# Kernel "conditioned residual, depth 2": the TensorE program of a 256-step recurrence written as a loop of one 16-step block

## What was changed

TensorE's part after the lead-in is one loop over n of a 16-step block (`pe.Fori`), in place of 256 written-out steps. All blocks have 16 steps. The buffers that TensorE touches in the loop lie at fixed places (two halves of `slots4`, one `x_now`, one `conv`, one `state` and `y`, `x1` and the recurrence banks by halves of 8 steps, one `h` of 16 steps). The waits in the loop are on values worked out from n. Columns are ordered by batch half, then step, then batch, so that conv, projections and drive read dense columns; the projections write PSUM with a stride; `outputs` works on 8 steps, with 64 columns a call in place of 128. The other engines' programs stay written out, with their schedules changed to the new halves; the dummy pieces that the last rounds of the loop do are released by extra increments.

```diff
--- before.py
+++ after.py
@@ -16,89 +16,34 @@
...
-PITCH = T * B + 64
-
-
-LENGTHS = [8, 8] + [16] * 15
-STARTS = [sum(LENGTHS[:n]) for n in range(len(LENGTHS))]
-BLOCKS = len(LENGTHS)
-
-GROUPS = [2, 4, 4, 3] + [2] * (BLOCKS - 4)
-EARLY = 5
-EARLY_COLS = sum(LENGTHS[:EARLY]) * B
-SLOT_HALO = 4 * B
-SLOT_COLS = SLOT_HALO + 2 * 16 * B
-SLOTS = 3
-RING = 4
-CONV_RING = 3
+
+
+
+STEPS = 16
+BLOCKS = T // STEPS
+HALVES = 2 * BLOCKS
+COLS = STEPS * B
+HCOLS = COLS // 2
+JCOLS = STEPS * BH
+
+GROUPS = [4, 4, 3] + [2] * (BLOCKS - 3)
+EARLY = 3
+SLOT = JCOLS + 4 * BH
+OUT_RING = 4
...
-
-def build(nc, xp, x4, vec, Wps, Wo, Wx, Wh, out):
+def build(nc, xb, x4, x4_first, vec, Wps, Wo, Wx, Wh, out):
...
         bp2 = sb("bp2", [P, 2])
 
-        x_sb = sb("x_sb", [P, 2, T * B])
-        early4 = sb("early4", [P, 2 * TILES, EARLY_COLS])
-        slots4 = sb("slots4", [P, SLOTS, 2 * TILES, SLOT_COLS])
-        conv = sb("conv", [P, CONV_RING, 2, 16 * B])
+        x_sb = sb("x_sb", [P, 2, 2, T * BH])
+        x_now = sb("x_now", [P, 2, 2, JCOLS])
+        early4 = sb("early4", [P, 2, TILES, 2, EARLY * JCOLS])
+        slots4 = sb("slots4", [P, 2, TILES, 2, SLOT])
+        conv_acc = sb("conv_acc", [P, 2, 2, JCOLS])
+        conv = sb("conv", [P, 2, 2, JCOLS])
         z_abs = sb("z_abs", [P, P])
...
-        h = sb("h", [P, RING, 2, 16 * B])
+        state = sb("state", [P, BH, STEPS + 1])
+        y = sb("y", [P, STEPS, BH])
+        x1 = sb("x1", [P, 2, 2, HCOLS])
+        h = sb("h", [P, 2, STEPS, B])
+        out_sb = sb("out_sb", [P, OUT_RING, 2, HCOLS])
...
+            def load_early(n, k):
+                sp.dma_start(early4[:, k, :, :, n * JCOLS:(n + 1) * JCOLS],
+                             x4_first[n, :, k].rearrange("p (c j n) -> p c j n", c=TILES, j=2)).then_inc(early_in[n][k], 16)
+
+            def load_slot(n, k):
+
+                if n > EARLY:
+                    sp.wait_ge(conv_summed[k], n)
+                sp.dma_start(slots4[:, k, :, :, :].rearrange("p c j n -> p (c j n)"), x4[n, :, k]).then_inc(slot_in[k], 16)
+
+            def load_x(n):
+                sp.dma_start(x_sb[:, :, :, n * JCOLS:(n + 1) * JCOLS],
+                             xb[n].rearrange("p (k j n) -> p k j n", k=2, j=2)).then_inc(x_in[n], 16)
+
+            def load_x_now(n):
+
+                if n > 2:
+                    sp.wait_ge(z_ready, n)
+                sp.dma_start(x_now[:, :, :, :].rearrange("p k j n -> p (k j n)"), xb[n]).then_inc(x_now_in, 16)
+
+            def store(i):
+
+                sp.wait_ge(out_ready, i + 1)
+                sp.dma_start(out[i], out_sb[:, i % OUT_RING, :, :].rearrange("p k n -> p (k n)")
+                             ).then_inc(stored[i % OUT_RING], 16)
+
+            load_early(0, 0)
...
+            for n in range(BLOCKS):
+                if n >= 1:
+                    store(2 * n - 1)
+                if n + 4 < BLOCKS:
+                    load_slot(n + 4, 0)
+                    load_slot(n + 4, 1)
+                if n + 4 == BLOCKS:
                     for k in range(2):
-                        sp.wait_ge(conv_summed[k], EARLY + 2 * (v - SLOTS) + 2)
-                sp.dma_start(slots4[:, v % SLOTS, :, :], x4[:, :, first:first + SLOT_COLS]).then_inc(slot_in[v % SLOTS], 16)
-
-            def load_x(n):
-                c = cols_of(n)
-                sp.dma_start(x_sb[:, :, c], xp[:, c].rearrange("(k p) n -> p k n", p=P)
-                             ).then_inc(x_in[n], 16)
-
-            def store(n, c):
-
-                sp.wait_ge(out_ready, parts_before(n) + c // PIECE + 1)
-                first = STARTS[n] * B + c
-                sp.dma_start(out[:, first:first + PIECE].rearrange("(k p) n -> p k n", p=P),
-                             x1[:, n % RING, :, c:c + PIECE]).then_inc(stored[n % RING], 16)
-
...
             def step(n, s, m):
 
-                g = STARTS[n] + s
-                act.wait_ge(mm_ready[m], 1 + g + 1 if m == 0 else g + 1)
-                if s == 0 and m == 0 and n >= RING:
-                    act.wait_ge(out_ready, parts_before(n - RING + 1))
-                cols = slice(s * B, (s + 1) * B)
-                nc.scalar.activation(h[:, n % RING, m, cols], rec_ps[n % 2][m][:, cols], ACT.Tanh).then_inc(h_ready[m], 1)
+                act.wait_ge(mm_ready[m], STEPS * n + s + 1)
+                if s % 8 == 0 and m == 0 and n >= 1:
+                    act.wait_ge(out_ready, 2 * n - 1 + s // 8)
+                src = rec_ps[s // 8][m][:, 0:HCOLS].rearrange("p (j t b) -> p j t b", j=2, t=8)[:, :, s % 8, :]
+                nc.scalar.activation(h[:, m, s, :].rearrange("p (j b) -> p j b", j=2), src, ACT.Tanh).then_inc(h_ready[m], 1)
 
             for n in range(BLOCKS):
...
+            def conv_piece(src, g, k, j, lo, groups):
+
+                for q in range(TILES):
+                    last = nc.tensor.matmul(conv_ps[k][q * Q:(q + 1) * Q, j, lo:], diag[:, g, k * TILES + q, :],
+                                            src(q), start=g == 0, stop=g == groups - 1, skip_group_check=True)
                 return last
 
...
+            def conv_early(n, k):
+
+                pe.wait_ge(early_in[n][k], 16)
+                if k == 0:
+                    pe.wait_ge(diag_ready, 2)
+                if n:
+                    pe.wait_ge(conv_ready[k], n)
+                for j in range(2):
+                    for g in range(GROUPS[n]):
+                        first = n * JCOLS - 4 * BH * g
+                        lo = max(0, -first)
+                        last = conv_piece(lambda q: early4[:, k, q, j, first + lo:first + JCOLS], g, k, j, lo, GROUPS[n])
+                last.then_inc(conv_summed[k], 1)
+
+            def conv_looped(k, i):
+
+                j, g = i // 2, i % 2
+                first = 4 * BH * (1 - g)
+                last = conv_piece(lambda q: slots4[:, k, q, j, first:first + JCOLS], g, k, j, 0, 2)
+                if i == 3:
+                    last.then_inc(conv_summed[k], 1)
+
+            def project(f, k):
+
                 for c in range(TILES):
                     at = f * N + c % 2 * Q
...
+                    nc.tensor.matmul(z_ps[c * Q:(c + 1) * Q, f * P:(f + 1) * P].rearrange("p (b t) -> p t b", b=BH),
+                                     Wps_sb[:, k, at:at + Q], conv[:, k, c // 2, :].rearrange("p (t b) -> p t b", b=BH),
+                                     start=k == 0, stop=k == 1, skip_group_check=True)
+
+            def inputs(src, k):
+
                 for c in range(TILES):
                     at = 2 * N + c % 2 * Q
...
+                    last = nc.tensor.matmul(z_ps[c * Q:(c + 1) * Q, 2 * P:3 * P].rearrange("p (b t) -> p t b", b=BH),
+                                            Wps_sb[:, k, at:at + Q], src[:, k, c // 2, :].rearrange("p (t b) -> p t b", b=BH),
+                                            start=k == 0, stop=k == 1, skip_group_check=True)
                 if k == 1:
                     last.then_inc(z_ready, 1)
 
...
+            def outputs(part):
+
+                to = x1_ps[:, part * COLS:(part + 1) * COLS].rearrange("p (m j n) -> p m j n", m=2, j=2)
+                src = y[:, part * 8:part * 8 + 8, :].rearrange("p t b -> p (t b)")
+                for m in range(2):
+                    for j in range(2):
+                        for c in range(TILES):
+                            at = m * P + c * Q
+                            last = nc.tensor.matmul(to[c * Q:(c + 1) * Q, m, j, :], Wo_sb[:, j, at:at + Q], src,
+                                                    start=True, stop=True, skip_group_check=True)
+                last.then_inc(output_ready, 1)
+
+            def drive(part, i):
+
+                m, k = i // 2, i % 2
                 for q in range(TILES):
                     at = m * P + q * Q
...
+                    nc.tensor.matmul(rec_ps[part][m][q * Q:(q + 1) * Q, 0:HCOLS], Wx_sb[:, k, at:at + Q],
+                                     x1[:, part, k, :], start=False, stop=False, skip_group_check=True)
+
+            def step(s, m, k):
+
+                to = rec_ps[s // 8][m][:, 0:HCOLS].rearrange("p (j t b) -> p j t b", j=2, t=8)[:, :, s % 8, :]
+                before = h[:, k, (s - 1) % STEPS, :].rearrange("p (j b) -> p j b", j=2)
+                for q in range(TILES):
+                    at = m * P + q * Q
+                    last = nc.tensor.matmul(to[q * Q:(q + 1) * Q], Wh_sb[:, k, at:at + Q], before,
+                                            start=False, stop=k == 1, skip_group_check=True)
+                if k == 1:
                     last.then_inc(mm_ready[m], 1)
 
             pe.wait_ge(cleared, 1)
...
+            for i in range(16):
+                last = nc.tensor.matmul(rec_ps[i // 2 % 2][i % 2][:, 0:HCOLS], zeros[:, :], zeros[:, :],
+                                        start=True, stop=True, skip_group_check=True)
+            last.then_inc(warmed, 1)
             pe.wait_ge(Wps_in, 16)
             pe.wait_ge(params_in, 16)
...
```

(143 more changed lines are left out.)

520 lines of the change are left out of this document (199 added, 321 removed).

## The program it belongs to

```python
# layer 0: causal conv with 16 taps given by cond_1024, then a diagonal scan over N = 64 states
conv = conv_b + sum(x_pad[:, k:k + L, :] * conv_w[k, 0] for k in range(16))
proj = conv @ Wp + bp
B_t = jax.nn.softplus(proj[..., :N])
C_t = jnp.tanh(proj[..., N:])
u = x @ Ws + bs
decay = 1.0 + dt * A
state = decay * state + dt * b_t * u_t          # per step
x1 = x + (c_t * state) @ Wo + bo

# layer 1: a dense recurrence, h0 = cond_1024
xW = jnp.einsum('ntd,dh->nth', x1, Wx) + b
h_next = jnp.tanh(h_prev @ Wh + xw_t)           # per step, 256 steps in order
x2 = x1 + hs
```

## The kernel as it stood

| what | value |
|---|---|
| time, median of 3 | 374.5 us (374.31 to 376.27) |
| the profiled execution: own time / span | 375.43 us / 373.6 us |
| TensorE matmul (PE) | 267.2 us busy, 72%, 11784 records |
| TensorE weight load (PEld) | 221.5 us busy, 59%, 11784 records |
| VectorE (DVE) | 154.3 us busy, 41%, 409 records |
| ScalarE (ACT) | 137.6 us busy, 37%, 693 records |
| GpSimd (POOL) | 28.6 us busy, 8%, 61 records |
| granted TensorE clock, mean | 0.909 of full speed |
| DMA | 29.23 MB moved, 78 GB/s in the mean |

### One profiled run, no edit

The page is one execution under the profiler, slowest core; times in us unless marked ns, Lnnn a source line. Parts: engine busy times, 40 slices in busy tenths (PEclk is TensorE's granted clock), DMA queues, the critical chain, the costliest instruction groups (busy, mean ns, idle before and its releaser), DMA issues.

```text
span 373.6 us, 25116 instructions
## 1 busy us (share of the span) xinstructions
PE 267.2 (72%) x11784; PEld 221.5 (59%) x11784; DVE 154.3 (41%) x409; ACT 137.6 (37%) x693; POOL 28.6 (8%) x61
## 2 busy tenths in 40 slices
PE   8759694878747777577776586586858677877765
PEld 7748583667636555466665465475746565655554
DVE  3430563726461637317263552807355272513000
ACT  3322413242514435143342434234343434444232
POOL 1000010000100100000010000001000000000010
PEclk9988996598998999689998999989999999898875
DMA  8990008000090003600045000820000000000001
GB/s 221 348 376 31 19 17 313 18 19 4 5 338 22 19 4 101 245 18 20 4 142 204 18 19 4 287 74 18 19 4 19 18 19 18 19 18 19 19 18 32
DMA packets 25607, 29.23 MB, mean 78 GB/s; under 512 B 1184, under 2 KB 19104, under 8 KB 25504
## 3 DMA queue, kind: packets, MB, share of 16 engines
q1 hardware_dynamic: 24768, 26.74, 21.7%
q10 hardware_dynamic: 736, 0.89, 0.8%
HBM read 23.43 MB, written 4.19 MB: 74 GB/s over the span
## 4 chain that ended last, share of the span: by engine, by line
PE 67%; issue 26%; ACT 3%; DMA 2%; SPq 1%; DVE 0%; POOLq 0%
PE psum L545 29%; PE psum L527 9%; PE psum L456 8%; PE psum L513 8%; PE psum L473 8%; PE psum L484 4%; DMA early<-in_x 2%; ACT h L390 2%; SPq L230 1%; ACT z_sq L340 0%; SPq L218 0%; ACT psum L353 0%; POOLq L103 0%; DVE conv L730 0%; DVE x L706 0%
## 5 line engine op out<-in xcount | busy, mean ns | idle before, releaser
L545 PE MATMUL psum<-h,Wh_sb 128*32 128x16 f32 x8160 | 151.5, 191 | 75.0 <-issue 68.5
L545 PEld LDWEIGHTS psum<-h,Wh_sb 128*32 128x32 f32 x8160 | 137.8, 118 | 104.5 <-issue 74.5
L390 ACT ACTIVATE h<-psum 128x16 f32<-128x16 f32 x512 | 89.3, 184 | 215.8 <-PE psum L545 207.6
L730 DVE SCALAR_TENSOR_TENSOR conv<-x_sb,params,conv 128x256 f32<-128x256 f32 x188 | 88.4, 511 | 0.0
L527 PE MATMUL psum<-x,Wx_sb 128*32 128x128 f32 x1024 | 56.2, 285 | 7.8 <-issue 7.3
L456 PE MATMUL psum<-slots,diag 128*32 128x128 f32 x768 | 45.0, 286 | 4.9 <-issue 4.3
L651 DVE SCALAR_TENSOR_TENSOR z_log<-z_sq,z_exp 128x128 f32<-128x128 f32 (+1 forms) x17 | 5.2, 307 | 98.3 <-ACT z_sq L340 98.3
L285 POOL TENSOR_TENSOR x<-x,h 128x256 f32<-128x256 f32 x32 | 23.7, 742 | 284.9 <-ACT h L390 284.9
L473 PE MATMUL psum<-conv,Wps_sb 128*32 128x128 f32 (+1 forms) x544 | 37.0, 385 | 5.9 <-issue 5.8
L513 PE MATMUL psum<-y,Wo_sb 128*32 128x128 f32 (+1 forms) x544 | 36.0, 388 | 5.0 <-issue 5.0
L706 DVE SCALAR_TENSOR_TENSOR x<-psum,params,x_sb 128x256 f32<-128x256 f32 (+1 forms) x34 | 14.3, 463 | 47.4 <-PE psum L513 47.4
(11 more groups left out here) (45 smaller groups left out, 89.4 us busy)
## 6 DMA issues: line engine op xcount, KB each, us to landing
slots<-in_x SPq DMA_DIRECT2D x6, 2304.0 KB, 9.9
out_dram<-x SPq DMA_DIRECT2D x32, 128.0 KB, 1.8
x_sb<-in_xp SPq DMA_DIRECT2D x15, 256.0 KB, 10.0
early<-in_x SPq DMA_DIRECT2D x3, 1024.0 KB, 10.9
early<-in_x SPq DMA_DIRECT2D x2, 512.0 KB, 6.0
x_sb<-in_xp SPq DMA_DIRECT2D x2, 128.0 KB, 6.6
Wx_sb<-in_Wx ACTq DMA_DIRECT2D x1, 256.0 KB, 6.7
Wh_sb<-in_Wh ACTq DMA_DIRECT2D x1, 256.0 KB, 6.9
```

What stands on the lines that cost most here:

```text
L390: nc.scalar.activation(h[:, n % RING, m, cols], rec_ps[n % 2][m][:, cols], ACT.Tanh).then_inc(h_ready[m], 1)
L545: last = nc.tensor.matmul(rec_ps[n % 2][m][q * Q:(q + 1) * Q, s * B:(s + 1) * B], Wh_sb[:, k, at:at + Q], before[k], start=False, stop=k == 1,
L730: ins = nc.vector.scalar_tensor_tensor(out=acc, in0=x_sb[:, half, c.start - s * B:c.stop - s * B], scalar=params[:, V_TAPS + half * TAPS + ...
```

## Measured

Run time went down by 36.7%.

The kernel after takes 236.89 us (median of 4 runs, 236.07 to 239.49) against 375.09 us before: a ratio of 0.633, with a 95% interval of 0.627 to 0.638. The profiled execution spans 237.7 us.

The account below looks back on a forecast made before the run. The prediction took TensorE's instruction supply, as much as the recurrence, to bound the kernel before. Sixteen blocks of 14.3 us (229), lead-in 35 and end 2 gave 266; 22 for other costs made 288 us, range 266 to 335.

Parts of the forecast that it names:

- Main cause: TensorE in the kernel before: instruction supply bounds it as much as the recurrence; idle time with nothing to wait for, 97 us.
- If it stays in TensorE's instruction store: Condition on the loop body of some 1500 matmul and weight-load instructions; if kept, a step costs 0.71 us.
- the slower ending near 465 us: Loop body not kept: six or seven blocks fetched again each round, about 27 us a round, plus 35; slower 0.19.
- the ten steps with 16 or more extra matmul records: Ten of a block's 16 steps: 0.44 us plus 0.50 to 0.60 for extra matmuls, about 1.0 us each.
- The sum: Sixteen blocks 229 us, with lead-in 35 and end 2 giving 266; added costs of 22 give 288.
- 14.3 us for a round: One 16-step block of the loop: 6 x 0.72 + 10 x 1.0 us.
- Dense columns are worth little on their own: TensorE's pieces beside the steps: dense columns shorten pieces that partly hide behind tanh; no size in us given.
- an estimated 22 us on top: Added to 266 us for ScalarE's work between two tanh, register values before 32 waits a block, and the jump.
- the fetches end after the lead-in: TensorE's loop: if the body stays in the store, no instruction fetches after the lead-in of 35 us.
- The lead-in: Start before the loop: grows from some 32 to an estimated 35 us, three 16-step blocks being loaded and convolved first.
- The cross-check: Whole kernel: 374.5 us before less 97 us of idle time gives 278, called close to 288.

## Review

### Why the prediction was right in its direction and wrong in its size

The forecast was 288 us, between 266 and 335, with 0.78 for faster; the kernel takes 236.9 us where it took 375.1.

- Main cause, predicted and shown: the kernel before waited for its instructions. It fetched 92 blocks of 256 TensorE instructions and stood idle 97 us of its span with nothing else to wait for. In the loop, 10 fetches suffice and the body stays in TensorE's store. With the loop alone written out again, all else as in the change, the kernel took 401.4 us with 98 fetches. The loop is thus worth 164 us beside dense columns and 127 us beside strided ones (400.9 to 274.1 us). The rest of the change without either is a loss of some 26 us against the kernel before; its six further fetches explain an estimated 11 of them, the rest stays open.
- "If it stays in TensorE's instruction store": right here, but by a smaller margin than I knew. The body has 1588 instructions. With 256 added it took 541 us, and with the same 256 and the loop's first instruction moved to the start of a block of 256 it took 255 us. With some 3170 instructions (two blocks of the recurrence a round) it took 446 us. So the slower ending near 465 us, had the store not kept the body, was a real risk. It was fairly priced too: nine fetches a round made rounds of 31.8 us ((541.4 - 32) / 16), 3.5 us each, and I had set 3.6.
- The first step that failed is the price of the ten steps with 16 or more extra matmul records. The sum set them at 1.0 us each, 0.44 for the step plus 0.50 to 0.60 for the extra records, as if one came behind the other. In the kernel after these ten last 0.76 us in the mean (7.6 us of a steady round of 12.03; the six light ones 0.74). Seven of the ten last 0.67 to 0.74 us, no longer than a light step. A dense piece takes 0.38 us from its first weight load to its last, overlaps the step's own loads at both ends, and fits into the time in which the step waits for tanh. Over 16 rounds 14.3 us for a round was 36 us too much, the largest error. The kernel before showed this already: its step from 211.60 to 212.34 us has 16 dense records behind it and lasts 0.74 us. Only the 0.60 us came from the rows that the prediction named, and it is that of a strided projection; 0.50 stands in none of them.
- "Dense columns are worth little on their own, since the pieces partly hide behind tanh" is the same failure. That pieces hide is true of dense ones alone. With the strided columns put back alone, the loop took 274.1 us, 37 us more, and a round 14.5 us, close to the 14.3 of the sum: what I had priced was a loop with strided columns. There the ten steps last 0.99 us in the mean. That the mean comes out at the forecast's 1.0 is partly luck, for dense pieces make steps of 0.71 to 0.94 us in it, and strided projections and outputs steps of 1.12 to 1.34. Written out, strided or dense made no difference (400.9 and 401.4 us), since there a longer piece falls into the wait for a fetch.
- The second step that failed is a term: an estimated 22 us on top for ScalarE's other work, the register values in front of the waits and the jump. Doing ScalarE's squares twice raised its busy time by 9.9 us and the time by 1.7 us, within the spread. With 132 more waits and register operations a round, eight in a row in each step, the kernel took 72 us more, 34 ns each. But of the 82 that the loop has most go by beside the wait for tanh. By the lengths of steps in the written-out kernel they and the jump cost an estimated 7 us in all. These 7 us are inside the 12.03 us of a round, so all 22 were too much on top of it.
- A third was left out, with the other sign: "the fetches end after the lead-in". The first pass through the body has to be fetched too. In it TensorE stood idle for 7.6 us, and the first round took 21.4 us, 9.4 more than a steady one. A granted clock of 0.72 from 47 to 59 us presumably makes up the rest. The lead-in was set at 35 us and ended at 31.7.
- Together: 36 us for the rounds, 22 for the added costs and 3 for the lead-in were too much, some 10 for the first round too little; 288 - 36 - 22 - 3 + 10 = 237.
- The cross-check, 375 less 97 giving 278, misled me. It takes idle time away and leaves the work between the gaps as slow as it was; but the strided pieces in it got faster too.

### What to carry to other kernels

Where an engine's idle time comes back at every 256 of its instructions, with nothing to wait for, count the instruction fetches. A loop whose body touches at most eight blocks of 256 took them away on TensorE, and the place of its first instruction decided between 255 and 541 us, so align it when the body is long. When one bound goes, price every other part of the change against the new bound, not against the old trace. Here the new bound is a step and its tanh, 0.72 us. A piece costs only what it sticks out beyond that: nothing for 16 dense records, 0.5 us for 16 strided ones. So dense columns were worth nothing with the loop written out and 37 us in the loop. Waits on computed values cost 34 ns each where eight stand in a row in the middle of a step, and almost nothing where the engine waits for tanh anyway.

### What the runs showed of the hardware that I had not expected

- One block too many costs all of them: with a body in nine blocks, nine were fetched in each round (146 fetches for 16 rounds), not one.
- An instruction fetch that TensorE has to wait for costs about 2 us of time, an estimate from three pairs of kernels whose matmuls are the same: 1.9 us in the loop written out (164.5 us for 88 fetches), 2.0 with two blocks of the recurrence a round (208.9 us for 104), 2.1 with the long body in nine blocks against eight (286.8 us for 135). Divided by all fetches, the times are not one figure: 4.1 us in the kernel before and in the written-out one (375.1 / 92 and 401.4 / 98), 3.7 in the body of nine blocks (541.4 / 146).
- A float32 step on one 128x128 tile instead of four tiles of 32 columns took 0.97 us of weight loads at full clock against 0.44. The granted clock then fell from 1.00 to 0.50, that is from 2.4 to 1.2 GHz, with TensorE busy without a gap before and after the fall, and stayed there to the end: 714.9 us. In the kernel after, busy 11.9 of 12.0 us with tiles, it stays at 1.00. What sets it off wasn't tested.
- With strided reads the next step's loads take longer as well: 0.60 us for 31 loads of the recurrence behind a strided projection, 0.46 us behind a dense one.
